# Four loads of a step issued at four places in place of one, in a one-core attention and LoRA kernel

### Which function is being tuned?

```python
q, k, v = x @ Wq.T, x @ Wk.T, x @ Wv.T        # HQ = 32, HK = 8, D = 128, HID = 512
q, k = rope(rmsnorm(q, q_norm_w)), rope(rmsnorm(k, k_norm_w))
k_all = concatenate([k_cache[block_table], k]); v_all = concatenate([v_cache[block_table], v])
scores = where(valid, q @ k_all.T * SCALE, -1e30)
o = softmax(scores) @ v_all
x = x + o @ Wo.T
logits = x @ Wr.T + 5.0 * one_hot(language)
gates = softmax over the top 2 of logits
out = x + x @ W.T + 2.0 * sum_e gates[e] * ((x @ A[e].T) @ B[e].T)
```

### What was edited?

Three waits are added on SyncE. `pe_s` counts heads whose scores are done (four a step), `pe_t` heads whose probabilities are transposed (four a step). xt_hi of pair g goes out where it did; xt_lo waits for the scores of the second head of step g - 3, the next step. From s = 9 on the load of w_raw waits for the third head's scores of step s, and that of wo_raw for the second head's transposes of step s.

```diff
                 sp.dma_start(xt_hi[:, g % 2, :].bitcast(F32), xsplit[g % B, :, 0, :]).then_inc(s_xback[g % 2], 16)
+                sp.wait_ge(pe_s, 4 * (g - 3) + 2)
                 sp.dma_start(xt_lo[:, g % 2, :].bitcast(F32), xsplit[g % B, :, 1, :]).then_inc(s_xback[g % 2], 16)
...
                     x_transposed(2, 1, 0, 4)
+                if s > B:
+                    wait(sp, pe_s, s, 4, 3)
                 if s + 1 in W_MID:
                     w_load(W_MID[s + 1])
                 for n in W_AT.get(s + 1, ()):
...
                 if s == HB:
                     natural_x(1)
+                if s > B:
+                    wait(sp, pe_t, s, 4, 2)
                 if s + 1 in WO_MID:
                     wo_load(WO_MID[s + 1])
                 for n in WO_AT.get(s + 1, ()):
```

### What does the profiler show before the change?

The page is one execution under the profiler, slowest core; times in us unless marked ns, Lnnn a source line. Parts: engine busy times, 40 slices in busy tenths (PEclk is TensorE's granted clock), DMA queues, the critical chain, the costliest instruction groups (busy, mean ns, idle before and its releaser), DMA issues.

```text
span 1207.3 us, 20844 instructions
## 1 busy us (share of the span) xinstructions
PE 1158.9 (96%) x6932; PEld 1026.8 (85%) x6932; DVE 858.7 (71%) x1883; ACT 927.6 (77%) x1832; POOL 802.9 (67%) x834
## 2 busy tenths in 40 slices
PE   7899999999999999999999999999999999999998
PEld 6788888888888888888888888888888888888887
DVE  7887777767676776777676677767677767767756
ACT  6788877777787787787787777778778778777751
POOL 5776766776776676776676677677667667667600
PEclk9899999999999999999999999999999999999999
DMA  6424322212212212212222221221221221221001
GB/s 235 148 71 129 101 80 92 79 60 92 91 48 93 92 47 92 93 57 81 92 68 71 92 77 63 93 91 48 93 92 47 91 91 57 79 82 50 22 1 70
DMA packets 53738, 98.11 MB, mean 81 GB/s; under 512 B 8704, under 2 KB 25984, under 8 KB 53376
## 3 DMA queue, kind: packets, MB, share of 16 engines
q1 hardware_dynamic: 41344, 63.21, 15.8%
q0 software_dynamic: 12288, 33.57, 8.6%
HBM read 90.45 MB, written 6.29 MB: 80 GB/s over the span
## 4 chain that ended last, share of the span: by engine, by line
PE 50%; issue 14%; DVE 13%; POOL 12%; ACT 5%; another core or an unknown queue 3%; DMA 1%; DVEq 0%; SPq 0%; ACTq 0%; POOLq 0%
PE ps_w L304 10%; PE ps_w L306 9%; PE ps_w L305 9%; PE ps_s L1272 9%; POOL wr L480 6%; POOL rstd L462 5%; PE ps_w L1281 5%; DVE sumsq L840 3%; DVE o_lo L773 3%; ACT o_hi L670 3%; PE ps_w L1255 2%; PE ps_w L1248 2%; PE ps_w L1350 2%; DVE pt_lo L773 2%
## 5 line engine op out<-in xcount | busy, mean ns | idle before, releaser
L450 POOL DMA_INDIRECT kv_raw<-kv,rows x256 | 255.3, 997 | 97.1 <-issue 62.4
L636 ACT ACTIVATE ps<-ps,recip 128x640 f32<-128x640 f32 x256 | 213.0, 832 | 101.2 <-DVE recip L881 100.8
L773 DVE TENSOR_TENSOR pt_lo<-ps_w,pt_hi 128x512 fp32r<-128x512 f32 x322 | 213.4, 687 | 71.8 <-ACT pt_hi L641 51.2
L630 ACT ACTIVATE ps<-ps,negmax 128x640 f32<-128x640 f32 x256 | 211.9, 828 | 59.6 <-issue 36.7
L874 DVE CUSTOM_DVE_ANT_0 ps<-ps_s,mask 128x640 f32<-128x640 f32 x256 | 209.1, 820 | 52.7 <-remote 39.0
L641 ACT ACTIVATE pt_hi<-ps_w 128x512 fp32r<-128x512 f32 x256 | 152.2, 595 | 58.3 <-PE ps_w L1281 47.6
L304 PE MATMUL ps_w<-w_hi,xt_hi 128*128 128x512 f32 (+1 forms) x496 | 177.2, 357 | 1.9 <-DVE xt_lo L773 0.8
L468 POOL TENSOR_TENSOR rot<-u,cos 128x640 f32<-128x640 f32 x63 | 137.5, 2183 | 60.4 <-DVE u L916 60.4
L306 PE MATMUL ps_w<-w_hi,xt_lo 128*128 128x512 f32 (+1 forms) x496 | 167.1, 337 | 0.0
L305 PE MATMUL ps_w<-w_lo,xt_hi 128*128 128x512 f32 (+1 forms) x496 | 166.7, 336 | 0.0
L1281 PE MATMUL ps_w<-cst,ps 128*128 128x128 f32 x1024 | 154.1, 273 | 2.0 <-DVE qt_lo L773 0.8
(11 more groups left out here) (180 smaller groups left out, 2633.6 us busy)
## 6 DMA issues: line engine op xcount, KB each, us to landing
xt_hi<-xsplit SPq DMA_DIRECT2D x56, 256.0 KB
xt_lo<-xsplit SPq DMA_DIRECT2D x56, 256.0 KB
w_raw<-wqkv SPq DMA_DIRECT2D x56, 192.0 KB
wo_raw<-wo SPq DMA_DIRECT2D x56, 128.0 KB, 4.2
kv_raw<-kv,rows POOLq DMA_INDIRECT x256
y<-x SPq DMA_DIRECT2D x8, 256.0 KB, 4.6
out<-y SPq DMA_DIRECT2D x8, 256.0 KB, 2.2
xsplit<-xt_hi SPq DMA_DIRECT2D x6, 256.0 KB
```

The lines of the kernel that those rows point to most:

```text
L450: pool.indirect_dma_start(kv_raw[:, g % 2, t, :], None, kv[:, :], bass.IndirectOffsetOnAxis(rows[:, g % B, t:t + 1], 0)).then_inc(s_kv[g % ...
L630: nc.scalar.activation(ps[:, h, :], ps[:, h, :], ACT.Exp, bias=negmax[:, s % 2, h:h + 1], scale=-1.0, accum_out=rowsum[:, s % 2, h:h + 1]) ...
L636: nc.scalar.activation(ps[:, h, :], ps[:, h, :], ACT.Copy, scale=recip[:, s % 2, h:h + 1]).then_inc(a_norm, 1)
L773: return nc.vector.tensor_tensor(out_ap, full, hi.bitcast(F32), ALU.subtract)
```

### How long did it take before?

| what | before |
|---|---|
| time, median of 3 runs | 1212.94 us (1212.94 to 1213.61) |
| profiled execution, its span | 1209.14 us, 1207.3 us |
| PE busy | 1158.9 us (96%) |
| DVE, ACT, POOL busy | 858.7, 927.6, 802.9 us (71, 77, 67%) |
| granted TensorE clock, mean | 0.997 |
| SyncE's issues in one step: xt_hi, xt_lo, w_raw, wo_raw | 612.97, 613.34, 613.82, 614.30 us |
| the next issue of xt_hi | 630.89 us |
| DMA busy share at 613-615, 615-617, 617-619, 619-621 us | 0.59, 0.95, 0.53, 0.00 |

### Faster or slower?

New time over old: 0.9971, so close to no change.

The changed kernel takes 1207.93 us (median of 20 runs, 1203.96 to 1214.88), the kernel before in the same sets of runs 1211.61 us (20 runs, 1209.78 to 1216.35). The ratio is 0.9971, 95% interval 0.9961 to 0.9981: faster by 0.3%, 3.7 us, where 23 us were forecast.

The account below looks back on a forecast made before the run. TensorE was taken to set the pace, losing 0.56 us a step waiting for o_lo; over 51 steps that is 28.6 us at most, four fifths about 23 us: 1212.9 - 23 = 1190 us, range 1179 to 1208 us.

Parts of the forecast that it names:

- The stall goes with the burst of loads: VectorE's idle before the second head's row maximum: 0.66 us with four loads, 0.49 us with two, none without loads.
- The stall sits at the head of the chain that ends in TensorE's wait for o_lo: From the second head's maximum through sums of squares, wr, o_hi and o_lo, each link starts the next, delaying the output projection.
- 0.56 us a step is all that TensorE can get back: TensorE's wait for o_lo before the output projection, 25.3 us in 45 steps, caps the gain per step.
- 51 steps: Steps 9 to 59, each taken to gain 0.56 us, 28.6 us at most.
- four fifths: Share of the 28.6 us taken, about 23 us, because xt_hi and the gathers still share the old place.
- The way to the other side: xt_lo and w_raw beside sums of squares and wr: stall 0.1 us longer in 51 steps, about 1218 us; slower: 0.05.

### Why the prediction missed: the gathers, not the loads, hold the scores' count

The forecast was 1190 us, a gain of 23 us, from moving three of a step's four loads. Measured were 1207.93 us against 1211.61 us, a gain of 3.7 us. The direction was right and the size was not. That the time still lies inside the range given, 1179 to 1208 us, by 0.07 us, and that the direction is right, is luck as far as the mechanism goes: the stall was put down to the wrong neighbour.

**The main cause.** In 49 of 52 steps of the kernel before, the count that says "the second head's scores are done" comes late, in nearly all of them some 1.6 us behind the end of the last pass. It does so while GpSimd issues its four gathers of cached keys and values a step, and the change doesn't touch those. With the second to fourth gather of a pair held back by one wait (the second starts 2.9 us behind the first, in place of 1.4 us), and all four loads left in one place, the kernel took 1169.78 us, ratio 0.9647 (0.9625 to 0.9669); with the gathers left out after the second pair it took 1168.49 us. With the gathers as they are and no load at all in the old place it took 1204.9 us, and 43 of 52 steps were as long as before, though in the held ones no packet of the loads' queue moved near the scores' end. The time of the hold goes with the gathers too: in the 48 steps of the kernel before that are held in full, the second maximum starts 1.87 to 1.93 us after the fourth gather does. In steps 5 to 8, where the scores end 0.5 to 0.9 us after that gather's start in place of 0.2 to 0.3 us, it is still 1.88 to 1.94 us, and the maximum comes only 1.06 to 1.37 us behind the scores.

**"The stall goes with the burst of loads": this step failed.** It was read from three steps, by the idle time before the second maximum: four loads 0.66 us, two loads 0.49 us, none 0. The last was one step that had escaped; with the gathers and no load the same step was held for 1.12 us in the run that had moved every load behind the scores. The opposite evidence stood in the trace of the kernel before. In one of its short steps the second gather was late without any change; GpSimd's timeline:

```profile
504.00 0.23 POOL L442 TENSOR_SCALAR rows<-rows 128x4 int32<-128x4 int32 x1
504.72 1.11 POOL L450 DMA_INDIRECT kv_raw<-kv,rows  x1 [0.49 <-POOL rows L442]
507.91 0.96 POOL L450 DMA_INDIRECT kv_raw<-kv,rows  x1 [2.08 <-issue]
```

VectorE's and SyncE's timeline of the same step of the kernel before:

```profile
508.56 0.81 DVE L874 CUSTOM_DVE_ANT_0 ps<-ps_s,mask 128x640 f32<-128x640 f32 x1
...
509.30 0.82 DVE L874 CUSTOM_DVE_ANT_0 ps<-ps_s,mask 128x640 f32<-128x640 f32 x1
```

```profile
506.28 0.33 SPq L364 DMA_DIRECT2D xt_hi<-xsplit  x1
506.65 0.43 SPq L365 DMA_DIRECT2D xt_lo<-xsplit  x1
507.12 0.43 SPq L378 DMA_DIRECT2D w_raw<-wqkv  x1
507.60 0.43 SPq L387 DMA_DIRECT2D wo_raw<-wo  x1
```

Four loads went out together, the second gather began 3.2 us after the first, and no maximum was held. In such a step the burst of loads alone holds nothing.

**"The stall sits at the head of the chain that ends in TensorE's wait for o_lo": right.** Where the stall was gone, TensorE's wait for o_lo fell from 30.2 us to 1.0 us in the run without gathers, and a step from 17.9 to 17.05 us.

**"0.56 us a step is all that TensorE can get back": mis-sized.** A step without the stall is 0.86 us shorter (median 17.91 to 17.05 us). The 0.56 us came from the idle time ahead of the matmuls, whose ends are modelled. TensorE's idle time ahead of their weight loads, 35.5 us in 43 waits, says 0.83 us and was the better row.

**"51 steps", of whose gain four fifths were taken: this is where the sum went.** Only 6 more of 52 steps are not long, 9 in place of 3, and some of them are shortened in part. Together they give 5.2 us in the profiled execution.

**The way to the other side, a stall moved along the chain: didn't come.** The chain after the change has the same links, and wr, which was to grow beside the moved loads, takes 1.41 us, before 1.42 us.

**What the change is worth of itself.** With the gathers held back the changed kernel took 1169.73 us and the kernel before 1169.78 us. No worth of its own shows, then: the 0.3% goes with a few more steps that escape the hold. Why these do, whether through the phase of gathers and scores or through the loads' traffic beside that of the gathers, isn't shown: moving xt_hi too gave 0.6% in the timed runs, but its profile has 9 shorter steps as well, no more.

What of a gather holds the count, GpSimd's work of issuing it or the traffic that follows, wasn't tried and stays open.

### What carries over to other kernels?

When a stall coincides with two things, look in the trace for steps that lack one of them before pricing the other: here two steps of 52 had the burst of loads beside late gathers, and both were short. When a wait ends on a releaser that the profile can't name, look at who else waits for the same count; if two engines go on at the same moment, the count is late, and the question is what else ran then. An issue of gathers that has slack, as here, can be held back by a wait: starting the second to fourth gather of a step 1.5 us later gave 3.5%, where moving the loads gave 0.3%.

### What did the runs show of the hardware?

TensorE's count of finished scores reached both waiting engines 1.6 us after the last pass (611.48 to 613.09 us) while GpSimd issued gathers. VectorE's own count wasn't held in that while: ScalarE's exponential of the first head, which needs the first maximum, starts at 612.19 us, 0.04 us after that maximum's last instruction ends. By the semaphore records of the kernel before most counts come within 15 ns of the end of their instruction, 81% of TensorE's and 87% or more of VectorE's, ScalarE's and GpSimd's. Of the Trainium skill, the page "Perfetto Trace Analysis", section "Tensor Engine Instruction (MATMUL, LD_WEIGHTS)", says that a matmul's end in a profile is an estimate and that its semaphore update is pushed once PSUM has acknowledged all bytes; the trace fits it in that the count can come later than the modelled end, and no run here shows at which of these points it was held.

GpSimd's gathers and SyncE's loads don't act alike on that count: four loads in 1.4 us without gathers left it alone (2.2 us of waiting in the whole run), four gathers without a load held it (1.12 us in one step with none left to issue). The Trainium skill's page "DMA: Bandwidth & Descriptors", section "SWDGE vs HWDGE vs iDMA", says that the descriptors of a DMA issued from GpSimd are computed in software there and written to rings in SBUF, and that those issued from SyncE don't take this path. The trace shows the two kinds of issue at 0.94 to 1.11 us and 0.33 to 0.44 us; that the path of the descriptors is what holds the count, no run here shows.
